# Softmax denominators of two key steps and two heads in four 32-column groups of the TensorE array, in an 8-core pre-norm transformer layer

## The edit

The denominator matmuls of two steps and two heads are issued together after the v products of both steps, as four matmuls with 32 columns of ones each, one in each group of 32 columns of the array: partitions 0 to 63 of bank 6 collect the even steps of the two heads, 64 to 127 the odd steps. VectorE then copies the odd half out, adds the even half to it by two additions of 64 x 256, and lays the result out as 128 x 256, so that one reciprocal of 256 columns does. The product of the output becomes eight pieces of 32 x 256. The eviction of the q or k unit that ends in the middle of a window moves from step 8 to between the fifth and the sixth of these pieces.

```diff
--- before.py
+++ after.py
@@ -659,20 +659,34 @@
                     e.wait_ge(*at("den", s, w))
                     if w >= 2:
                         e.wait_ge(*at("onm", s, w - 2))
-                    mark(e.tensor_copy(dsb[:, w % 2, :], PS[:, 6, :]), "dcp", s, w)
-
-            def norm_rec(w, h):
+
+                    mark(e.tensor_copy(dsb[0:64, w % 2, :], PS[64:128, 6, :]), "dcp", s, w, "odd")
+                    e.wait_ge(*at("dcp", s, w, "odd"))
+                    for h in range(2):
+                        hs_ = slice(h * 256, (h + 1) * 256)
+                        mark(e.tensor_tensor(dsb[64 * h:64 * h + 64, w % 2, 0:256], PS[0:64, 6, hs_],
+                                             dsb[0:64, w % 2, hs_], ALU.add), "dcp", s, w, h)
+
+            def norm_rec(w):
                 if w >= 0:
-                    x = dsb[:, w % 2, h * 256:(h + 1) * 256]
-                    e.wait_ge(*at("dcp", s, w))
-                    mark(e.reciprocal(x, x), "rec", s, w, h)
-
-            def norm_out(w):
-                if w >= 0:
-                    j, qw = divmod(w, 4)
-                    e.wait_ge(*at("rec", s, w, 1))
-                    mark(e.tensor_tensor(o_fm[:, j, qw * 512:(qw + 1) * 512], PS[:, 4 + w % 2, :],
-                                         dsb[:, w % 2, :], ALU.mult), "onm", s, w)
+                    x = dsb[:, w % 2, 0:256]
+                    e.wait_ge(*at("dcp", s, w, 1))
+                    mark(e.reciprocal(x, x), "rec", s, w)
+
+            def norm_out(w, parts):
+
+                if w < 0:
+                    return
+                j, qw = divmod(w, 4)
+                e.wait_ge(*at("rec", s, w))
+                for x in parts:
+                    h, r0 = x // 4, 32 * (x % 4)
+                    q0, d0 = qw * 512 + h * 256, 64 * h + 32 * (x % 4 // 2)
+                    m = e.tensor_tensor(o_fm[r0:r0 + 32, j, q0:q0 + 256],
+                                        PS[r0:r0 + 32, 4 + w % 2, h * 256:(h + 1) * 256],
+                                        dsb[d0:d0 + 32, w % 2, 0:256], ALU.mult)
+                if x == 7:
+                    mark(m, "onm", s, w)
 
             def wsum(i):
                 e.wait_ge(*at(f"wst{i % NWS}", i))
@@ -720,13 +734,15 @@
                         if pj_of(n):
                             pj_evict(s, e, *pj_of(n), 7)
                         norm_den(w - 1)
-                        norm_rec(w - 1, 0)
+                        norm_rec(w - 1)
                         if pj_of(n + 2):
                             pj_evict(s, e, *pj_of(n + 2), 7)
-                        norm_rec(w - 1, 1)
-                        norm_out(w - 1)
+                        norm_out(w - 1, range(5))
+
+                        if j + 1 < NP:
+                            qk_evict(j + 1, 2 * qw, 7)
+                        norm_out(w - 1, range(5, 8))
                     if kt == 8 and j + 1 < NP:
-                        qk_evict(j + 1, 2 * qw, 7)
                         if s == 0 and w in FOLD:
                             fold_round(w, 1)
                     if s == 0 and n in SUM_AT:
@@ -738,9 +754,8 @@
                     if w >= NWIN - 2:
                         ln2_dve(e, s, 0, (w - NWIN + 2) * KT + kt, 8)
             norm_den(NWIN - 1)
-            norm_rec(NWIN - 1, 0)
-            norm_rec(NWIN - 1, 1)
-            norm_out(NWIN - 1)
+            norm_rec(NWIN - 1)
+            norm_out(NWIN - 1, range(8))
             for g in range(NG):
                 if g > 0:
                     hq(e, s, g - 1, 0)
@@ -993,12 +1008,18 @@
                 for a in range(2):
                     e.matmul(PS[64 * a:64 * a + 64, 4 + w % 2, :], v_tm[:, kt, j * 128 + a * 64:j * 128 + a * 64 + 64],
                              exps[:, n % 4, a, :], start=kt == 0, stop=kt == KT - 1)
+
+            def den(n):
+
+                w, kt = divmod(n, KT)
                 if kt == 0 and w >= 1:
-                    e.wait_ge(*at("dcp", s, w - 1))
-                for a in range(2):
-                    m = e.matmul(PS[64 * a:64 * a + 64, 6, :], oneb[:, 0:64],
-                                 exps[:, n % 4, a, :], start=kt == 0, stop=kt == KT - 1)
-                if kt == KT - 1:
+                    e.wait_ge(*at("dcp", s, w - 1, 1))
+                for x in range(2):
+                    for a in range(2):
+                        r0 = 64 * x + 32 * a
+                        m = e.matmul(PS[r0:r0 + 32, 6, :], oneb[:, 0:32], exps[:, (n + x) % 4, a, :],
+                                     start=kt == 0, stop=kt == KT - 2, tile_position=(0, r0))
+                if kt == KT - 2:
                     mark(m, "den", s, w)
 
             def scores(n):
@@ -1056,8 +1077,10 @@
                 if n >= 2:
                     pv(n - 2)
                     pv(n - 1)
+                    den(n - 2)
             pv(NST - 2)
             pv(NST - 1)
+            den(NST - 2)
             for g in range(NG):
                 for n in range(32):
                     fw, k = divmod(n, 4)
@@ -1152,7 +1175,7 @@
         elif k >= 2:
             e.wait_ge(*at("xt", s, ti - 2))
         elif g == 1:
-            e.wait_ge(*at("dcp", s, NWIN - 1))
+            e.wait_ge(*at("dcp", s, NWIN - 1, 1))
             e.wait_ge(*at("pres", s, *divmod(NPJ - 1, 2)))
         elif g == 2:
             e.wait_ge(*at("pres", s, KT - 1, 1))
```

## The program it belongs to

```python
x = x + attn(layernorm(x))          # x: 16 x 2048 x 1024, 16 heads of 64
x = x + ffn(layernorm(x))

# attn: q and v have a LoRA term folded in, q,k,v from one 1024 x 3072 projection
attn = softmax(einsum('bhnd,bhmd->bhnm', q, k) * 64 ** -0.5, axis=-1)
out  = einsum('bhnm,bhmd->bhnd', attn, v)      # then out @ w_proj + b_proj

# ffn: ternary weights, activations rounded to 8 bits per row
gate = silu(bitlinear(x, w_gate)); up = bitlinear(x, w_up)      # 1024 -> 4096
y    = bitlinear(gate * up, w_down)                              # 4096 -> 1024
```

## The kernel as it stood

| what | value |
|---|---|
| time, median of 3 (lowest, highest) | 2945.54 us (2944.93, 2945.59) |
| time of the profiled execution, and its span | 2944.18 us, 2942.6 us |
| busy: TensorE, VectorE, ScalarE | 2784.1, 1639.1, 1520.7 us |
| chain that ended last: TensorE, VectorE | 79%, 9% |
| q, k projection L930: idle before, released by the eviction L609 | 35.5 us |
| busy in 1900:2000 us (attention, s = 1): TensorE, VectorE, ScalarE | 100.00, 33.96, 89.44 us |
| busy in 650:700 us (attention, s = 0): TensorE, VectorE, ScalarE | 42.11, 42.87, 40.62 us |

### One profiled run, no edit

The page is one execution under the profiler, slowest core; times in us unless marked ns, Lnnn a source line. Parts: engine busy times, 40 slices in busy tenths (PEclk is TensorE's granted clock), DMA queues, the critical chain, the costliest instruction groups (busy, mean ns, idle before and its releaser), DMA issues.

```text
span 2942.6 us, 46238 instructions; the slowest of 8 cores (2928.3 to 2942.6 us)
## 1 busy us (share of the span) xinstructions
PE 2784.1 (95%) x15957; PEld 1146.3 (39%) x15957; DVE 1639.1 (56%) x2444; ACT 1520.7 (52%) x1780; POOL 177.8 (6%) x176
## 2 busy tenths in 40 slices
PE   4999988888999999999989999999999999999998
PEld 2333322222344444444444333333334444444443
DVE  5577878887665836535454333333366583662541
ACT  2388877776532524313320888888853252441330
POOL 0000011112301000000000000000040100000000
PEclk9999999999999999999999999999999999999999
DMA  7387766655623242342352000000062324232223
GB/s 194 110 251 232 235 215 207 204 192 175 187 94 122 83 147 86 109 129 86 119 190 61 12 8 8 8 8 1 30 201 100 108 94 140 83 115 94 101 94 108
DMA packets 93790, 348.85 MB, mean 119 GB/s; under 512 B 10112, under 2 KB 10112, under 8 KB 78720
## 3 DMA queue, kind: packets, MB, share of 16 engines
q1 hardware_dynamic: 74944, 282.44, 29.9%
q0 software_dynamic: 18624, 63.45, 7.4%
HBM read 308.10 MB, written 50.33 MB: 122 GB/s over the span
## 4 chain that ended last, share of the span: by engine, by line
PE 79%; DVE 9%; issue 6%; DMA 5%; ACT 1%; DVEq 0%; POOL 0%; SPq 0%; POOLq 0%; ACTq 0%
PE ps_all L1077 27%; PE ps_all L1202 14%; PE ps_all L1016 8%; PE ps_all L994 7%; PE ps_all L930 7%; PE ps_all L999 6%; PE ps_all L923 3%; DVE dsb L668 2%; PE ps_all L1141 2%; PE ps_all L1177 2%; DMA xs<-x 1%; DVE wtmp L690 1%; DMA xr<-x 1%; DVE wst L688 1%; DVE dsb L662 1%
## 5 line engine op out<-in xcount | busy, mean ns | idle before, releaser
L491 ACT ACTIVATE exps<-ps_all 128x1024 bf16<-128x1024 f32 x1024 | 1004.9, 1022 | 327.4 <-PE ps_all L1016 323.1
L1077 PE MATMUL ps_all<-gus,xi_fm 128*128 128x512 fp8e4 x4096 | 918.1, 379 | 4.5 <-DVE hbuf L753 4.5
L510 ACT ACTIVATE silu<-ps_all,col 128x512 f32<-128x512 f32 x256 | 176.0, 687 | 775.4 <-PE ps_all L1077 775.1
L1077 PEld LDWEIGHTS ps_all<-gus,xi_fm 128*128 128x128 bf16 x4096 | 391.4, 98 | 445.0 <-issue 8.6
L1202 PE MATMUL ps_all<-ds,hi_fm 128*128 128x512 fp8e4 x2048 | 453.5, 381 | 6.9 <-DVE hi_fm L891 3.6
L1016 PE MATMUL ps_all<-qk 64*128 64x512 bf16 x2048 | 401.6, 389 | 7.9 <-ACT exps L491 4.5
L994 PE MATMUL ps_all<-exps,v_tm 128*64 128x512 bf16 x2048 | 407.1, 394 | 0.0
L999 PE MATMUL ps_all<-exps,oneb 128*64 128x512 bf16 x2048 | 394.7, 382 | 0.8 <-DVE dsb L662 0.8
L930 PE MATMUL ps_all<-xn_fm,wqk 128*128 128x512 bf16 x1024 | 299.7, 388 | 35.5 <-DVE qk L609 35.5
L1202 PEld LDWEIGHTS ps_all<-ds,hi_fm 128*128 128x128 bf16 x2048 | 198.8, 98 | 240.8 <-issue 13.2
L1016 PEld LDWEIGHTS ps_all<-qk 64*128 64x128 bf16 x2048 | 99.0, 93 | 428.5 <-issue 426.8
(11 more groups left out here) (93 smaller groups left out, 1690.8 us busy)
## 6 DMA issues: line engine op xcount, KB each, us to landing
wst<-w_ffn SPq DMA_DIRECT2D x96, 1024.0 KB, 7.7
gus<-s_g SPq DMA_DIRECT2D x64, 512.0 KB, 3.6
gus<-s_u SPq DMA_DIRECT2D x64, 512.0 KB, 4.6
ds<-s_d SPq DMA_DIRECT2D x128, 256.0 KB, 2.9
xs<-x SPq DMA_DIRECT2D x32, 512.0 KB, 5.4
xr<-x SPq DMA_DIRECT2D x32, 512.0 KB, 5.7
s_x<-xr POOLq DMA_DIRECT2D x32, 512.0 KB, 4.3
rl<-s_x SPq DMA_DIRECT2D x32, 512.0 KB, 4.9
```

What stands on the lines that cost most here:

```text
L491: mark(e.activation(exps[:, n % 4, :, :], PS[:, 2 * (n % 2):2 * (n % 2) + 2, :], AF.Exp, scale=ASCALE), "ex", s, n)
L510: mark(e.activation(silu[:, n % 2, :], PS[:, 2 * (n % 2), :], AF.Silu, scale=cl(c_gs + (g % 2) * GT + k)), "si", s, g, n)
L1077: m = e.matmul(PS[:, 2 * (n % 2) + u, :], xi_fm[:, g % 2, cc, k * 128:(k + 1) * 128], gus[:, fw % 2, u, cc * 512:(cc + 1) * 512], start=cc ...
```

## Timing with the edit

Run time went up by 2.0%.

The changed kernel takes 3005.93 us (median of 8 executions) against 2945.57 us; the ratio is 1.0205, with a 95% interval of 1.0193 to 1.0217. It is 60 us slower.

What follows compares the result with a forecast made beforehand. It took TensorE to bound the attention in s = 1 and VectorE in s = 0. Terms -22 - 6 + 4 + 17 + 4 = -3 gave 2942.5 us, predicted as 2942, 8 times in 10 within 2914 to 2966.

Steps and rivals of the forecast that it cites:

- a gain in s = 1: Attention half s = 1: -22 us over 224 pairs of steps from shorter TensorE work, against +4 us of waiting for bank 6.
- a loss in s = 0: Attention half s = 0: longer VectorE work, +17 us in about 14 bound windows and +4 us in 14 with a fold.
- The grouping on TensorE: Denominator matmuls in s = 1: three slots of four, one more shape change, 0.10 us saved a pair, -22 us over 224.
- The wait for bank 6: Window head in s = 1: bank free after copy and two additions, 1.6 us; TensorE waits some 0.15 us a window, +4.
- The windows without projections: Windows of both s that have no q, k projection: a gain of 6 us in all.
- VectorE's work: Copy, additions, reciprocal and pieces per window: 6.2 us against 4.9; net +1.2 in about 14 bound windows of s = 0, +17.
- The windows with a fold: 14 windows of s = 0: earlier eviction saves a wait of about 0.9 us, leaving +0.3 each, +4 us.
- What set the window before: s = 0 window of 20.37 us: VectorE bound, idle only 2.5 us while TensorE works from last eviction to denominators.

## Looking back

### Why the prediction was wrong

The forecast was 2942 us, no measurable change as the sum of a gain in s = 1 and a loss in s = 0. Measured were 3005.9 us, above the range. The gain from TensorE was there; the loss in s = 0 was 66 us where the terms for it had 21.

**The main cause.** The output product in eight pieces of 32x256 in place of one of 128x512 lengthens VectorE's window, in the half of the attention where VectorE also has to work on the weights. The eight take 3.49 us a window where one product took 0.61. With the mid-window eviction back at step 8, the changed kernel took 3070 us with the eight pieces and 2900 us with two pieces of 128x256 in their place. The eight pieces and the moved eviction alone, put on the kernel before, brought it from 2945.2 to 3054.5 us. The grouped denominators alone, with VectorE's work as before, made it faster, 2917 to 2920 us.

**The grouping on TensorE: right.** The prediction took one slot of 0.22 us less for a pair of steps, less one more change of tile shape, 0.10 us net. The four matmuls in 32-column groups took 0.33 us with the gap behind them, a pair of steps went from 2.16 to 2.06 us, and with the grouping alone 28 windows of s = 1 fell by 22.7 us; -22 was forecast. The Trainium skill, TensorEngine Tiling (Array Packing), section Key Properties, says that a change of the tiling mode drains the engine; the 0.1 us at each change of shape in the trace agrees, between 64 and 32 columns too.

**The wait for bank 6: right in kind, too small.** Before the next denominators can start, a copy and two additions have to be done. The forecast was 0.15 us a window, +4 us. With these and two product pieces a window of s = 1 took 16.84 us against 16.51 with the grouping alone, 0.33 us, +9 us; the first denominators of a window start 0.88 us behind the v products where other pairs have 0.56, which is this wait. With eight pieces and the moved eviction the window is 16.92 us. Half of the gain in s = 1, 11.6 of 22.7 us, went to the two together.

**The windows without projections: wrong.** A gain of 6 us was forecast for both s together. They gained 1.8 us in s = 0 and lost 6.3 us in s = 1: there TensorE's waits of more than 0.2 us, most of them in front of the output projection, add up to 10.5 us where they had 3.6. With two product pieces in place of eight (and the eviction at step 8) they have 3.9 us, and the stretch is 2 us shorter than before.

**VectorE's work: the term that was mis-sized.** The forecast had +1.3 us a window, and counted 1.2 of it in one half of the windows of s = 0 and 0.3 in the other, 21 us; measured were 7.12 against 4.87, +2.25 us, and 28 times that is 63 us of the 66 lost there. (What the clock adds and what the earlier eviction saves, both below, are not in this product.) Copy and additions took 1.77 us (forecast 1.6), the reciprocal 1.86 (1.8), and the eight pieces 3.49 (2.8). The step that failed was to price a piece of 256 columns at half of one of 512. The two sizes last 420 and 692 ns (means of the pieces and of the product of 128x512): half the columns take 272 ns less, so by these two about 150 ns of each instruction don't depend on its width. The Trainium skill, VectorE: DVE Perf Modes, section The TRN2 errata — SBUF-src ops pay a fixed extra latency per instruction, says that many small tiles pay this latency each, and gives (N+151)/0.96 ns for an fp32 tensor_tensor, checked there at 512 and 2048 elements; for 256 columns that is an estimate of 424 ns, and the trace's 420 agrees. Behind each other, the 32x256 pieces start 0.43 us apart, so nothing of it was hidden.

**The windows with a fold: wrong.** In these VectorE also adds the LoRA term to a piece of the q or projection weights. The forecast let the earlier eviction save a wait of 0.9 us in each of them, which left +0.3 us. The first fourteen windows, eleven of them with a fold, became 2.3 us longer each, 32 us in all. The earlier eviction did save time there, 22 us, for with it back at step 8 these windows took 321 us in place of 299. But VectorE's idle time in them hardly changed, 57.8 us before and 61.5 after, while the rest of its time grew by 28.5 us. That they grew by VectorE's work is read from this; how much the clock has in it (TensorE's clock was never at the lower level in them before, and for 61 us after) was not separated.

**What set the window before: misread.** VectorE's 2.5 us of idle time were laid to TensorE's work behind the last eviction. The trace of before shows that TensorE did not wait for that eviction; it waited 2.98 us in the middle of the window for the other one, which stood behind the normalisation and a rounding. So the window of 20.37 us was 9.5 us of VectorE, from the copy to the end of that eviction (625.71 to 635.18), and then 10.7 us of TensorE up to the denominators; VectorE's other two roundings were not on the path. By this path, whatever the normalisation grows by lengthens the window in full. With the eviction moved forward TensorE no longer waits there, and the path is all of VectorE's work (683.08 to 703.44, 20.36 us) and then 3.43 us of TensorE. Moving the eviction was worth a lot, 64 us: with it back at step 8 the changed kernel took 3070 us, and TensorE waited 1.35 us for it even in s = 1. It gave back less than the pieces took.

**The clock: missing from the sum.** In the changed kernel TensorE's waiting in a rounding window is one stretch of 5.23 us at its end. Behind it the granted clock is 0.50, 1.2 GHz, and the matmuls between the last eviction and the denominators, on which VectorE waits, took 3.43 us where they had taken 2.51. Filling TensorE's idle time in twelve windows with matmuls of no use raised the mean clock of 200 to 700 us from 0.88 to 0.96, brought this stretch to 2.13 us, and took 17 us off, 3005.9 to 2988.6 us: so at least 17 of the 60 us are the clock. It is not only the long wait that does it. In the kernel before, waits of 2.65 to 3.35 us were followed by the lower clock in five cases of 14; in the changed kernel with two product pieces and the eviction at step 8, waits of 2.28 to 2.45 us were followed by it in all 14; and with the eviction back at step 8 the wait is 5.33 us in the middle of the window, and the clock over 200 to 700 us was 0.86, no better. Both parts of the change lower it: over the whole execution the mean clock is 0.992 before, 0.984 with the grouping alone, 0.977 with the eight pieces and the moved eviction alone, 0.971 in the changed kernel. With the grouping alone the clock over 200 to 700 us fell from 0.98 to 0.93, and fourteen windows of s = 0 became 8 us longer with the same work on VectorE. Why the clock fell behind some waits of the kernel before and not behind others was not tried. The Trainium skill, TensorE: Matmul & The Clock Gate, section HAM oscillation — how this bites in real kernels, tells of an engine throttled again by its waits for data; here the waits are for VectorE.

The parts add up in a rounding window: VectorE's normalisation +2.25, the wait for the denominators +0.92 (with the clock kept up the wait was 2.13, so by this the clock adds 1.30 and the shorter TensorE work takes off 0.38), and 0.25 in its other work, 3.42 us, the difference between 23.79 and 20.37.

### To carry to other kernels

Count instructions on the engine that absorbs a layout: a TensorE saving of 0.10 us a pair of steps, 0.8 us a window, was paid for by eight more VectorE instructions a window (2956 against 2444 over 64 windows), each with its fixed part. Before pricing a move, find the wait that ends last in each stretch of the window, with its releaser, and not only the engine that is busiest. Where TensorE waits anyway, look at the granted clock right behind the wait, in more than one window: here it fell behind waits of 2.3 us in one kernel and stayed up behind some of 3 us in another.

### What the runs showed of the hardware

- Eight pieces of 32x256 on VectorE, each on another group of partitions than the one before, start 0.43 us apart, their full duration of 0.42 and a bit. Two pieces of 128x256 take 0.67 us together, so they overlap, as the product of 128x512 did with what followed (0.61 us to the next start, 0.69 long). The two additions of 64x256, which write to different partitions, start 0.45 us apart. Whether the change of partitions is the reason wasn't tried: the number of partitions and where they start were never changed apart.
- Four matmuls of 128x512 in four groups of 32 columns run at the same time: all four and the gap behind them in 0.33 us, where two in groups of 64 columns had 0.22 without and 0.31 us with it.
- Matmuls that compute nothing of use, issued while TensorE would wait, made the kernel 17 us faster when put into twelve windows. With all 27 windows filled they cost more than they gave, 3022.1 us.
- The lower TensorE clock followed a wait of 2.98 us in one window of the kernel before (two matmuls in 1.01 us) and not in another (0.59 us). With the grouped denominators and two product pieces it followed all 14 waits of 2.28 to 2.45 us.
